# A decoder's keys and values quantised by GpSimd and ScalarE beside the first score pass

**Profile.** One profiled execution on the slowest core, in us unless ns is written; L12 is line 12 of the kernel. 1 busy time (PEld: TensorE's weight loads), 2 busy tenths in 40 slices (PEclk: granted clock), 3 DMA queues, 4 the chain that ended last, 5 costly groups with the idle time before them and its releaser, 6 DMA issues.

```text
span 604.1 us, 10651 instructions
## 1 busy us (share of the span) xinstructions
PE 439.8 (73%) x3742; PEld 285.5 (47%) x3742; DVE 466.5 (77%) x972; ACT 300.3 (50%) x549; POOL 273.3 (45%) x347
## 2 busy tenths in 40 slices
PE   1967761667798788677877888787776858878781
PEld 1525550344555565434444454454334427767670
DVE  6797899899739976999989999999999744322145
ACT  1451330453450075488877888789894104343330
POOL 6431728997690065403324143432201146887850
PEclk9996795699979999999989898999998899999997
DMA  8750000001600000389999999999999389985545
GB/s 287 211 210 1 0 1 1 1 1 27 113 0 2 1 1 3 37 132 173 169 174 183 175 176 174 177 182 184 177 189 159 98 250 303 248 219 98 94 73 190
DMA packets 186100, 73.89 MB, mean 122 GB/s; under 512 B 159104, under 2 KB 183616, under 8 KB 186048
## 3 DMA queue, kind: packets, MB, share of 16 engines
q1 hardware_dynamic: 181056, 65.35, 52.0%
q0 software_dynamic: 4992, 7.87, 7.1%
HBM read 27.56 MB, written 7.88 MB: 59 GB/s over the span
## 4 chain that ended last, share of the span: by engine, by line
DVE 50%; PE 20%; DMA 10%; issue 9%; POOL 5%; ACT 4%; SPq 1%; DVEq 0%; POOLq 0%; ACTq 0%
DVE nm L1576 20%; DVE AT L1399 5%; DMA sums<-A,slot_token 5%; PE ps L818 3%; DMA A<-in 2%; DMA A<-A 2%; POOL A L609 2%; PE ps L986 1%; PE ps L1059 1%; PE ps L837 1%; DVE b L1582 1%; PE ps L998 1%; DVE XN L1218 1%; POOL sums L619 1%; DVE AT L1269 1%
## 5 line engine op out<-in xcount | busy, mean ns | idle before, releaser
L759 ACT ACTIVATE A<-ps,b,sq 128x1024 int16<-128x1024 f32 x128 | 154.2, 1205 | 38.6 <-DVE b L1582 33.9
L1576 DVE TENSOR_REDUCE nm<-ps 128x1 f32<-128x1024 f32 x128 | 154.8, 1210 | 3.4 <-PE ps L1059 3.4
L1059 PE MATMUL ps<-big,ctx_sb 128*128 128x512 bf16 x256 | 81.5, 402 | 40.1 <-ACT A L759 36.8
L1069 PEld LDWEIGHTS ps<-VI,A 128*128 128x128 f16 x1024 | 43.0, 97 | 47.2 <-DMA A<-A 23.2
L1646 DVE TENSOR_TENSOR AT<-AT,ps 128x128 f32<-128x128 f32 x32 | 9.2, 286 | 58.6 <-ACT AT L775 58.6
L1069 PE MATMUL ps<-VI,A 128*128 128x16 f16 x1024 | 45.4, 171 | 8.8 <-DMA A<-A 8.3
L1059 PEld LDWEIGHTS ps<-big,ctx_sb 128*128 128x128 bf16 x256 | 19.2, 100 | 65.4 <-ACT A L759 48.8
L609 POOL DMA_INDIRECT A<-x_rows,slot_token x32 | 34.5, 1077 | 22.6 <-DVE big L1570 13.1
L619 POOL DMA_INDIRECT sums<-A,slot_token x24 | 39.3, 1638 | 11.5 <-ACT A L785 5.8
L1117 PE MATMUL ps<-big,identb 128*128 128x256 bf16 x192 | 38.1, 291 | 0.0
L547 POOL TENSOR_SCALAR veps<-mv 128x1 f32<-128x1 f32 (+1 forms) x15 | 3.5, 231 | 75.6 <-DVE mv L1413 75.6
(11 more groups left out here) (298 smaller groups left out, 1075.6 us busy)
## 6 DMA issues: line engine op xcount, KB each, us to landing
A<-in SPq DMA_DIRECT2D x32, 256.0 KB, 3.7
A<-in SPq DMA_DIRECT2D x32, 128.0 KB, 4.3
A<-in SPq DMA_DIRECT2D x2, 1024.0 KB, 14.4
sums<-zeros SPq DMA_DIRECT2D x4, 512.0 KB, 5.0
A<-A SPq DMA_TRANSPOSE x128, 3.3
A<-sums SPq DMA_DIRECT2D x8, 256.0 KB, 4.6
X<-in SPq DMA_DIRECT2D x1, 1024.0 KB, 5.9
big<-in SPq DMA_DIRECT2D x1, 1024.0 KB, 8.7
```

Source lines behind the costliest of these rows:

```text
L759: a.activation(Y5[:, n % YB, :], ps[:, 2 * (n % 3):2 * (n % 3) + 2, :], ACT.Exp, scale=sq5[:, q, h:h + 1], bias=b5[:, n % 4:n % 4 + 1], ac ...
L1059: done = T.matmul(ps[:, 2 * (n % 3) + c, :], QT5[:, q % 2, h // 2, h % 2, :], KT5[:, h // 2, c * 512:(c + 1) * 512], start=True, stop=True)
L1069: done = T.matmul(ps[:, 6 + q % 2, h * HD:(h + 1) * HD], PT5h[:, m % YB, k, :], VI[:, k, h * HD:(h + 1) * HD], start=(k == 0), stop=(k == 7))
L1576: v.tensor_reduce(nm5[:, n % 4:n % 4 + 1], ps[:, 2 * (n % 3):2 * (n % 3) + 2, :].rearrange("p a c -> p (a c)"), AX.X, ALU.max, negate=True ...
```

**Starting point.**

| | before |
|---|---|
| time, median of 3 (us) | 611.44 (611.01 to 613.1) |
| the profiled execution's own time / its span (us) | 605.82 / 604.1 |
| busy: PE, DVE, ACT, POOL (us of the span) | 439.8, 466.5, 300.3, 273.3 |
| DVE, PE, DMA, POOL, ACT in the chain that ended last | 50%, 20%, 10%, 5%, 4% |

**Task.**

```python
# 1. layer 0 attention runs over the batch of 4 (sequence axis = batch axis), 16 heads of 16, 4 key/value heads
x = x + L0_attn(layernorm(x))
# 2. layer 0 cross-attention: softmax(xn^T ctx / 16) per batch
x = x + L0_xattn(layernorm(x), ctx, ctx)
# 3. layer 0 feed-forward with int8 activations and ternary weights
x = x + L0_ffn(layernorm(x))
# 4. layer 1 latent attention: queries and keys through 64-wide projections
x = x + L1_attn(layernorm(x))
# 5. layer 1 cross-attention, 16 heads of 16 over all 1024 rows
kv = ctx @ Wkv + bkv                                   # (1024, 2, 16, 16)
fq(t, axis): s = max(max|t|, axis) / 127; return round(t / s) * s
q, k, v = fq(q / 4, -1), fq(k, -1), fq(v, rows)        # keys: per row and head; values: per column
p = fq_unsigned(softmax(q @ k^T)); x = x + (p @ v) @ Wp + bp
# 6. layer 1 mixture of 32 experts, top 8 of 64 routes
x = x + moe(layernorm(x))
```

**Change tried.** Sums of the first attention: two of VectorE's score products and three of its eight value sums go to GpSimd or fall away, each value product of a first row is written straight to its place, and the output projection uses six PSUM banks in place of two. Keys and values: the bias comes in by a matmul with one row of ones, the last two tiles are projected after four residuals, and the quantisation leaves the feed-forward part for the first score pass, GpSimd doing the multiplications and subtractions and ScalarE the rounding and casting. The key maxima move behind the low-rank norm, the value maxima go over absolute values that ScalarE writes. The up projections begin when half of the normalised low-rank tiles are there, the last two value tiles and the value scales' spreading follow the second of them, and filler matmuls are added. Constant set-up moves behind the first norm.

```diff
             for iq in queries:
                 eng.wait_ge(S["qkv_ready"], 2 * iq + j + 1)
-                for ik in range(iq + 1):
+                for ik in keys or range(iq + 1):
...
+                    at = AT[:, j, :] if iq == 0 else prod[j][:, iq * (iq + 1) // 2 + ik, :]
                     w = SC[:, j * 4 + iq, ik, :].rearrange("p (g r) -> p g r", g=4).unsqueeze(3).to_broadcast([P, 4, 4, HD])
                     vv = qkv_heads(2 * ik + j, 80, HD).unsqueeze(2).to_broadcast([P, 4, 4, HD])
-                    o = prod[j][:, iq * (iq + 1) // 2 + ik, :].rearrange("p (g r d) -> p g r d", g=4, d=HD)
+                    o = at.rearrange("p (g r d) -> p g r d", g=4, d=HD)
                     e.tensor_tensor(o, vv, w, ALU.mult).then_inc(done, 1)
...
-            g.memset(zeros[:, :], 0.0).then_inc(S["pads_ready"], 1)
-            g.memset(kpart[:, :, :, 3, :].rearrange("p t h d -> p (t h) d"), 0.0).then_inc(S["pads_ready"], 1)
...
 
-            score_products(pool, g, 1, S["prod1_ready"])
+            g.memset(zeros[:, :], 0.0).then_inc(S["pads_ready"], 1)
+            g.memset(kpart[:, :, :, 3, :].rearrange("p t h d -> p (t h) d"), 0.0).then_inc(S["pads_ready"], 1)
+            score_products(pool, g, 1, S["prod1_ready"], range(0, 3))
+            score_products(pool, g, 0, S["prod1_ready"], range(3, 4), range(2, 4))
+            score_products(pool, g, 1, S["prod1_ready"], range(3, 4))
...
+            done = 22
+            for iq in (1, 2):
+                off = iq * (iq + 1) // 2
+                for ik in range(1, iq + 1):
+                    pool.wait_ge(S["prod1_ready"], done)
+                    first = prod[1][:, off, :] if ik == 1 else AT[:, 2 * iq + 1, :]
+                    g.tensor_tensor(AT[:, 2 * iq + 1, :], first, prod[1][:, off + ik, :], ALU.add).then_inc(S["prod1_ready"], 1)
+                    done += 1
             norm_rstd(1)
...
-            for t in range(NT):
-                pool.wait_ge(S["kv_copied"], t + 1)
-                g.tensor_tensor(KV[:, t, :], KV[:, t, :], bkvr[:, :], ALU.add).then_inc(S["kv_ready"], 1)
-            norm_rstd(2)
...
-            for t in range(NT):
-                c = 8 * t
-                kt = KV[:, t, 0:D].rearrange("p (h d) -> p h d", h=H)
-                a = ktmp[:, 0, :].rearrange("p (h d) -> p h d", h=H)
-                b = ktmp[:, 1, :].rearrange("p (h d) -> p h d", h=H)
-                if t == 0:
-                    pool.wait_ge(S["kscale_ready"], 3)
-                if t > 0:
-                    pool.wait_ge(S["kq_step"], c)
-                g.tensor_tensor(a, kt, rk[:, t, :].unsqueeze(2).to_broadcast([P, H, HD]), ALU.mult).then_inc(S["kq_step"], 1)
-                pool.wait_ge(S["kq_step"], c + 1)
-                g.tensor_scalar(b, a, ROUND, -ROUND, ALU.add, ALU.add).then_inc(S["kq_step"], 1)
...
-                g.tensor_tensor(a, b, sk[:, t, :].unsqueeze(2).to_broadcast([P, H, HD]), ALU.mult).then_inc(S["kq_step"], 1)
...
-                g.tensor_copy(kpart[:, t, :, 0, :], a).then_inc(S["kq_step"], 1)
...
-                g.tensor_tensor(b, a, kpart[:, t, :, 0, :], ALU.subtract).then_inc(S["kq_step"], 1)
...
-                g.tensor_copy(kpart[:, t, :, 2, :], a).then_inc(S["kq_step"], 1)
...
-                g.tensor_tensor(KV[:, t, D:2 * D], KV[:, t, D:2 * D], rv, ALU.mult).then_inc(S["vint_ready"], 1)
-                pool.wait_ge(S["vint_ready"], 2 * t + 1)
-                g.tensor_scalar(VI[:, t, :], KV[:, t, D:2 * D], ROUND, -ROUND, ALU.add, ALU.add).then_inc(S["vint_ready"], 1)
+                g.tensor_tensor(KV[:, t, D:2 * D], KV[:, t, D:2 * D], rv, ALU.mult).then_inc(S["quant_step"], 1)
+            pool.wait_ge(S["kscale_ready"], 3)
+            for t in range(NT):
+                kt = KV[:, t, 0:D].rearrange("p (h d) -> p h d", h=H)
+                g.tensor_tensor(kt, kt, rk[:, t, :].unsqueeze(2).to_broadcast([P, H, HD]), ALU.mult).then_inc(S["quant_step"], 1)
+            for s in range(NT + 2):
+                if s < NT:
+                    kt = KV[:, s, 0:D].rearrange("p (h d) -> p h d", h=H)
+                    pool.wait_ge(S["quant_round"], rounded("k_int", s))
+                    g.tensor_tensor(kt, kt, sk[:, s, :].unsqueeze(2).to_broadcast([P, H, HD]), ALU.mult).then_inc(S["quant_step"], 1)
+                for i in (1, 2):
+                    t = s - i
+                    if 0 <= t < NT:
+                        kt = KV[:, t, 0:D].rearrange("p (h d) -> p h d", h=H)
+                        pool.wait_ge(S["quant_round"], rounded(f"part{i - 1}", t))
+                        g.tensor_tensor(kt, kt, kpart[:, t, :, i - 1, :], ALU.subtract).then_inc(S["quant_step"], 1)
 
             pool.wait_ge(S["out2_psum"], NB)
             g.memset(ctx_sb[:, :, :], 0.0).then_inc(S["pads_ready"], 1)
...
-            for t in range(NT):
+            def copy_kv(t):
...
+            for t in range(NT - 2):
+                copy_kv(t)
+                if t == 2:
...
+            for t in range(NT - 2, NT):
+                copy_kv(t)
...
+            a.activation(VABS[:, :, :], KV[:, :, D:2 * D], ACT.Abs).then_inc(S["vabs_ready"], 1)
...
+                if j == 2:
+                    values4_out(NT - 2)
+                    values4_out(NT - 1)
+                if j == 3:
+                    act.wait_ge(S["vstat_psum"], 2)
+                    a.activation(svrow[:, :, :], ps[:, 0, :].rearrange("p (a c) -> p a c", a=4), ACT.Copy).then_inc(S["vrow_ready"], 1)
...
+            def round_up(t, rows, source):
+
+                act.wait_ge(S["quant_step"], stepped(source, t))
+                a.activation(rows, rows, ACT.Identity, bias=roundc[:, 0:1]).then_inc(S["quant_round"], 1)
+
+            def round_down(kind, t, dst, rows):
+
+                act.wait_ge(S["quant_round"], rounded(kind, t))
+                a.activation(dst, rows, ACT.Identity, bias=roundc[:, 1:2]).then_inc(S["quant_round"], 1)
+
+            def cast_part(i, t):
+
+                act.wait_ge(S["quant_step"], stepped(("scale", "rest", "last")[i], t))
+                a.activation(kpart[:, t, :, i, :], KV[:, t, 0:D].rearrange("p (h d) -> p h d", h=H), ACT.Copy).then_inc(S["quant_round"], 1)
+
+            for s in range(NT + 1):
+                if s < NT:
+                    round_up(s, KV[:, s, D:2 * D], "v")
+                if s >= 1:
+                    round_down("v_up", s - 1, VI[:, s - 1, :], KV[:, s - 1, D:2 * D])
+            for s in range(NT + 3):
+                if s < NT:
+                    round_up(s, KV[:, s, 0:D], "k")
+                if 0 <= s - 1 < NT:
+                    cast_part(0, s - 1)
+                if s < NT:
+                    round_down("k_up", s, KV[:, s, 0:D], KV[:, s, 0:D])
+                for i in (1, 2):
+                    if 0 <= s - i - 1 < NT:
+                        cast_part(i, s - i - 1)
...
+            def project_kv(t):
+
+                if t >= 2:
+                    pe.wait_ge(S["kv_copied"], t - 1)
+                for k in range(KD):
+                    T.matmul(ps[:, 4 + t % 2, :], ctxT[:, k, t * P:(t + 1) * P], wkv5[:, k, :], start=(k == 0), stop=False)
+                T.matmul(ps[:, 4 + t % 2, :], onesf[0:1, :], bkvr[0:1, :], start=False, stop=True).then_inc(S["kv_psum"], 1)
+
...
+            keep_warm(7, 8)
+            pe.wait_ge(S["wscale_ready"], 1)
+            pe.wait_ge(S["kv_copied"], NT - 2)
...
-                    to_T(1, s, AT[:, PARITY_ORDER[s], :], S["at_ready"], s + 1)
+                    t = PARITY_ORDER[s]
+                    ready, count = {0: ("prod0_ready", 9), 1: ("prod1_ready", 13), 3: ("prod1_ready", 23), 5: ("prod1_ready", 25)}.get(t, ("at_ready", (0, 1, 2, 3, 0, 0, 0, 4)[s]))
+                    to_T(1, s, AT[:, t, :], S[ready], count)
                 if s >= 1:
-                    project(1, s - 1, PARITY_ORDER[s - 1], 2 + (s - 1) % 2, wprojT, D, S["proj_psum"], S["x_ready"], s - 2)
+                    project(1, s - 1, PARITY_ORDER[s - 1], 2 + (s - 1) % 6, wprojT, D, S["proj_psum"], S["x_ready"], s - 6)
+            pe.wait_ge(S["x_ready"], 4)
+            for t in range(NT - 2, NT):
+                project_kv(t)
...
-            pe.wait_ge(S["vscale_ready"], 4)
-            for a in range(2):
-                for k in range(KD):
-                    last = T.matmul(ps[:, 7, (a * KD + k) * P:(a * KD + k + 1) * P], svb[:, a * KD + k, :], identf[:, :], start=True, stop=True)
-            last.then_inc(S["vstat_psum"], 1)
...
+            def values4(t):
...
+                T.matmul(ps[:, 6 + t % 2, 0:D], CNT[LOW:P, t * P:(t + 1) * P], wuv[LOW:P, :], start=True, stop=True).then_inc(S["v4_psum"], 1)
...
+                    pe.wait_ge(S["cnT_ready"], s - 1)
+                keep_warm(s % 2, 1)
+                pe.wait_ge(S["cn_ready"], 2 * (s + 1))
+                T.transpose(ps[:, s % 2, 0:P], CN[:, s, :], identf[:, :]).then_inc(S["cnT_psum"], 1)
+                if s >= 2:
+                    values4(s - 2)
             for j in range(8):
```

(124 more changed lines are left out.)

50 lines of the change are left out of this document (15 added, 35 removed).

**After the run.** The edit saved 3.1% of the run time.

The kernel after takes 593.88 us (593.47 to 594.07, four runs) against 611.39 us of before on the same chip, a ratio of 0.969 (95% interval 0.965 to 0.973): 17.5 us less. The profiled execution took 593.47 us with a span of 591.7 us. A second profile of before (first experiment) had a span of 609.9 us; up to the score pass it agrees with the first within 0.1 us everywhere, so stages up to there can be read to a tenth.

The account below looks back on a forecast made before the run. VectorE was taken to set the pace from the first products to the score pass. Savings of 3.6 + 4.5 + 8 + 3 + 1 + 3 less 3 given back made 20 us: 591 us, 80% between 582 and 600.

Parts of the forecast that it names:

- GpSimd beside VectorE, 8 us, of it 3 us at each of two norms: Norms, roundings, feed-forward: without GpSimd's bias and key quantisation alongside, VectorE gains 3 us per norm, about 4 us elsewhere; 8 counted.
- Key maxima, 3 us: Layer 0's cross-attention: the key maxima with their reciprocal leave VectorE's path, saving 3 us.
- Six banks, 4.5 us: First attention's output projection: from value sums' end to the norm's second half, 12.65 us shrinks to about 8, saving 4.5.
- Fewer sums and products, 3.6 us: First attention: fewer value sums on VectorE save about 2.6 us, two score products fewer about 1 us.
- Value maxima 1 us: Value maxima, ahead of the score pass: the change to them saves 1 us.
- up projections 3 us: Up projections, ahead of the score pass: the earlier start and fillers give about 3 us.
- 3 us given back by late masks and by the key maxima at their new place: Score pass and up projections: first masks some 2 us late, key maxima delay the up projections about 1 us.

Follow-up runs that it names:

- first experiment: The kernel before, unchanged, run again for a second profile: 611.61 us.

**Why the prediction came out near, and where its steps failed.**

The forecast was 591 us, from a sum of 23 us saved and 3 us given back; 593.88 us was measured. The main cause of the outcome is as forecast: in the kernel before VectorE mostly sets the pace up to the score pass of layer 1's attention, and the bias additions, the key quantisation and the key maxima no longer slow or lengthen its work there. By the start of that pass the new kernel is 21.3 us ahead: 6.0 us of it by the first attention and its output projection, 10.6 us in the stages from the second norm to the last feed-forward maximum, where the key work was taken away, and 4.7 us in the value maxima and the up projections. With the bias additions and three quarters of the old key work put back on GpSimd, the rest left new, the pass starts 7.2 us later and the kernel takes 601.5 us (median; one of four runs took 594.75 us); with only the key maxima put back to their old place it starts 6.9 us later. The two must not be added, since both contain a part of the feed-forward stage. That VectorE sets the pace holds less in the new kernel: from 97 to 124 us the chain of waits runs over TensorE and ScalarE, and a feed-forward tile there takes 4.2 to 5.3 us.

That the total came so near is in part luck. The 3 us that were to be given back in the pass and just ahead of it were not; 3.8 us were lost behind it instead, for which the forecast has no term.

- *GpSimd beside VectorE, 8 us, of it 3 us at each of two norms.* The size nearly held, the places did not: the two norms gave 0.5 and 2.9 us, the roundings 1.3 us, the feed-forward part 3.0 us. At the first of those norms the scalings fell from 5.16 to 1.38 us, but the first matmuls of cross-attention then waited for TensorE, which had two key and value tiles to project, 5.8 us with their bias (VectorE idle 3.36 us). Without the bias and the filler matmuls that idle time was 1.12 us, and the pass started 2.6 us earlier. The slowing itself is shown: four scalings took 1.38 us alone and 5.41 us beside GpSimd's additions (1.35 us each, an addition 1.45 us), a reduction over 1024 elements 1.21 us either way. The Trainium skill ("SBUF — State Buffer", "SBUF: two separate sides") has a port pair that VectorE and GpSimd lock in turn, each for a whole instruction; a VectorE operation needs it in a two-port mode or, against a GpSimd operation that reads SBUF, with two SBUF inputs. The trace agrees in that the scalings are stretched and the reduction is not; which mode an operation ran in no run here shows.
- *Key maxima, 3 us.* Measured 2.9 us. Not foreseen: putting them back cost 4.0 us more in the feed-forward part, where the granted clock was 0.50 and 0.58 from 94 to 114 us instead of 0.94 and 1.00. With GpSimd's work put back the clock there was lower too, 0.67 and 0.75. So what the new kernel gained in that part (33.3 to 30.4 us) hangs on TensorE's clock as well as on GpSimd's absence, and the two shares are not told apart.
- *Six banks, 4.5 us.* This step failed. The stretch from the last sum to the second half of the norm did shrink, by 3.6 us (12.65 to 9.03), but with two banks put back it was 0.7 us longer and no more; with the fillers and the bias matmuls taken out as well, 2.9 us of 3.6 were still there. What remains, by elimination, is the re-spread of the sums: before, TensorE paused 2.89 us for a residual while VectorE was still adding, its clock then stood at 0.5, and projections took 2 us each; with VectorE's sums ending 3.4 us earlier that pause shrank to 0.22 us and the clock in the stretch was 1.00. Neither the re-spread sums alone nor the pause alone was tried.
- *Fewer sums and products, 3.6 us.* The value sums gave 2.1 us (7.44 to 5.33; four of VectorE's eight sums left it, one more than the description of the change says). Of the score products' 0.8 us only 0.3 us were left at the value sums: VectorE waited 0.42 us for TensorE's weight total and 0.41 us for the exponential, where before it had waited for the exponential alone, 0.36 us.
- *Value maxima 1 us, up projections 3 us.* The traces show 1.5 us from the last feed-forward maximum to the fourth norm and 3.2 us from there to the score pass; neither was isolated.
- *3 us given back by late masks and by the key maxima at their new place.* This step failed. The forecast took 30 us for GpSimd, 40 operations at 0.746 us with nothing in it for the hand-offs, against a pass of 28 us; they took 27.2 us with their waits and began 5.6 us ahead of the pass. GpSimd ended the quantisation at 182.1 us, and the first mask was wanted at 191.4 us; the key maxima ran while VectorE would have waited for TensorE. Still, of 21.3 us at the start of the pass 17.5 us arrived at the end, by the medians. The 3.8 us went behind that point, where VectorE's and TensorE's work is the same in both kernels. Two profiles of the kernel before, equal to 0.1 us up to the pass, have 46.96 and 50.28 us between its end and the first reduction of the next attention, and 202.5 and 204.8 us in that attention; the new kernel has 48.96 and 207.9 us, and its granted clock was 0.66 just behind the pass. From the end of the pass to the start of that attention's last reduction, six kernels with the new quantisation, this one and its five variants, took 253.3 to 258.4 us, and the two profiles of before 248.2 and 253.9 us. How much of the 3.8 us belongs to the change stays open.

**What to carry to other kernels.**

Work of GpSimd that is off the chain can still sit on it, by stretching VectorE's scalings (1.38 to 5.41 us for four); put it beside reductions, as here, where 32 of them, all from PSUM, took 27.8 us with GpSimd busy for most of the time and with GpSimd empty. An operation that leaves the busiest engine saves its full time only if the next wait isn't already another engine's: look at what ends last there with the operation taken away, here TensorE with two late tiles and a bias of 1.1 us each. And where two profiles of one kernel differ, first mark up to where they agree, and read the stages only that far to a tenth.

**What the runs showed that was not expected.**

- A matmul with one row of weights costs about as much as one with 128: the bias row took 1.12 us for 512 columns in float32, two full-height steps of the same projection 1.88 us.
- 2.9 us more on VectorE ahead of the feed-forward part left TensorE at a granted clock of 0.50 and 0.58 from 94 to 114 us (0.94 and 1.00 without them), and cost 4.0 us further on; the matmuls were the same.
- Five filler matmuls, the same in both kernels and not on the chain of waits before, are now on it twice: from 114.64 us and from 119.95 us, 1.08 us for the five, in the feed-forward part's last tiles, whose steps are 5.3 and 4.6 us there and 4.2 to 4.3 us in the three ahead of them.
